# Where three bins of transposes stand in TensorE's queue among the next unit's scores

**Trace summary.** One profiled execution on the slowest core, in us unless ns is written; L12 is line 12 of the kernel. 1 busy time (PEld: TensorE's weight loads), 2 busy tenths in 40 slices (PEclk: granted clock), 3 DMA queues, 4 the chain that ended last, 5 costly groups with the idle time before them and its releaser, 6 DMA issues.

```text
span 786.3 us, 10640 instructions
## 1 busy us (share of the span) xinstructions
PE 624.4 (79%) x3513; PEld 360.5 (46%) x3513; DVE 641.4 (82%) x1161; ACT 626.7 (80%) x482; POOL 120.5 (15%) x75
## 2 busy tenths in 40 slices
PE   2636565978897979888889797979788979868997
PEld 1322223544553536354545363636354535455674
DVE  5887998798979697989896969798989796975152
ACT  2223988799979799999997979999999797983631
POOL 2025005000100030103000301020103010304000
PEclk9856556789869799798986979979898697987999
DMA  4004330000000000000000000000000000000000
GB/s 111 0 0 51 84 107 28 14 14 14 14 15 14 14 15 13 14 13 13 13 13 13 13 10 17 9 18 12 15 13 13 0 1 0 1 1 1 1 25 30
DMA packets 13561, 15.08 MB, mean 19 GB/s; under 512 B 2400, under 2 KB 7904, under 8 KB 13536
## 3 DMA queue, kind: packets, MB, share of 16 engines
q1 hardware_dynamic: 12528, 14.23, 7.0%
q10 hardware_dynamic: 1008, 0.53, 0.3%
HBM read 9.50 MB, written 4.19 MB: 17 GB/s over the span
## 4 chain that ended last, share of the span: by engine, by line
PE 41%; ACT 26%; issue 16%; DVE 15%; DMA 1%; SPq 1%; ACTq 0%; DVEq 0%
PE PS L862 14%; ACT X L410 11%; PE PS L845 7%; ACT Z L411 7%; PE PS L870 6%; DVE Z L620 4%; PE PS L886 4%; DVE Z L633 3%; ACT PT L420 3%; PE PS L848 2%; ACT Z L406 2%; ACT L410 2%; ACT L449 1%; PE PS L928 1%; PE PS L939 1%
## 5 line engine op out<-in xcount | busy, mean ns | idle before, releaser
L620 DVE TENSOR_SCALAR_CACHE_REDUCE Z<-PS 128x512 f32<-128x512 f32 (+3 forms) x384 | 195.1, 554 | 67.1 <-PE PS L848 61.8
L862 PE MATMUL PS<-ident,Z 128*128 128x128 f32 x1152 | 202.7, 305 | 43.1 <-ACT PT L420 43.1
L420 ACT ACTIVATE PT<-PS 128x512 f32<-128x512 f32 x288 | 163.6, 602 | 67.8 <-PE PS L870 61.7
L862 PEld LDWEIGHTS PS<-ident,Z 128*128 128x128 f32 x1152 | 157.0, 159 | 81.3 <-ACT PT L420 42.8
L629 DVE TENSOR_TENSOR Z<-Z,X 128x4616 f32<-128x4616 f32 x32 | 178.6, 5588 | 0.0
L845 PE MATMUL PS<-Ks,Qs 64*128 64x512 bf16 (+3 forms) x384 | 147.8, 415 | 25.9 <-DVE Z L620 21.4
L633 DVE TENSOR_TENSOR Z<-Z 128x4616 f32<-128x4616 f32 x32 | 158.6, 4960 | 0.0
L311 POOL TENSOR_TENSOR Dg<-nident,Z 128x1024 bf16<-128x1024 f32 x32 | 70.0, 2188 | 534.4 <-DVE Z L633 534.4
L886 PE MATMUL PS<-PT,Vg 128*18 128x512 f32 (+7 forms) x768 | 110.3, 615 | 42.1 <-DVE yS L640 42.1
L410 ACT ACTIVATE X<-Z,mhalf 128x4616 f32<-128x4616 f32 x32 | 132.3, 4136 | 12.8 <-DVE Z L624 12.6
L411 ACT ACTIVATE Z<-Z,phalf 128x4616 f32<-128x4616 f32 x32 | 132.1, 4128 | 0.0
(11 more groups left out here) (131 smaller groups left out, 358.3 us busy)
## 6 DMA issues: line engine op xcount, KB each, us to landing
Qs<-qk_parts SPq DMA_DIRECT2D x56, 48.0 KB
Ks<-qk_parts SPq DMA_DIRECT2D x56, 48.0 KB
qk_parts<-Z SPq DMA_DIRECT2D x6, 256.0 KB, 3.9
qk_parts<-PT SPq DMA_DIRECT2D x6, 256.0 KB, 3.2
xres<-in_L_attn_x SPq DMA_DIRECT2D x4, 256.0 KB, 5.6
out<-X SPq DMA_DIRECT2D x4, 256.0 KB, 2.3
Qs<-qk_parts SPq DMA_DIRECT2D x28, 32.0 KB
Ks<-qk_parts SPq DMA_DIRECT2D x28, 32.0 KB
```

Of the source, the lines that this page charges most:

```text
L420: nc.scalar.activation(PT[:, u % 2, k, :], PS[:, T0 + k % NTB, :], ACT.Exp, scale=-SIGMA).then_inc(p_ready, 1)
L620: nc.vector.tensor_scalar(Z[:, u, own:own + w], PS[:, Z0 + i % NZB, 0:w], ONE_EPS, None, ALU.max, ALU.min, accum_out=Z[:, u, col:col + 1]) ...
L862: mm(PS[:, bank, o:o + P], Z[:, u, OFF[t] + jt * P:OFF[t] + (jt + 1) * P], ident[:], is_transpose=True, start=(o == 0), stop=True, skip_gr ...
```

**Old kernel.**

- Time, median of 3 runs: 788.6 us (784.01 to 789.07)
- Profiled execution: time and span: 786.3 us
- TensorE matmul (PE) busy: 624.4 us (79%)
- VectorE (DVE) busy: 641.4 us (82%)
- ScalarE (ACT) busy: 626.7 us (80%)
- GpSimd (POOL) busy: 120.5 us (15%)
- ACT L420 (exponentials): idle before them: 67.8 us, of it 61.7 us for PE L870
- PE L862 (transposes): idle before them: 43.1 us, for ACT L420
- DVE L620 (clamps): idle before them: 67.1 us, of it 61.8 us for PE L848

**Computes.**

```python
neg_inner = einsum('bhie,bhje->bhij', tq, tk) - einsum('bhid,bhjd->bhij', sq, sk)
dist = arccosh(maximum(neg_inner, 1.0 + 1e-07))
scores = -dist ** 2 / sqrt(D)                 # causal mask, D = 8
attn = softmax(scores, axis=-1) * spike_mask
y = einsum('bhij,bhjd->bhid', attn, v)
```

**Change tried.** The first three bins of the second unit of a pair follow the scores with the indices 5, 7 and 9 (of 0 to 11) in place of 2, 4 and 6. The list is used in one place, in `pe_step`; the operations are the same.

```diff
 EXPS = 6
-BIN_AFTER = (2, 4, 6)
+BIN_AFTER = (5, 7, 9)
```

**After the run.** Change in run time: -3.7%.

The changed kernel took 758.46 us (median of 5 executions, 752.19 to 759.77), the kernel before 788.22 us (5 executions, 780.26 to 789.07): a ratio of 0.9627, 95% interval 0.9576 to 0.9678. The profiled execution after is the shortest of its five (752.19 us, span 750.4), so its profile overstates the gain by some 6 us.

A forecast was written before the change was run, and what follows sets the result against it. ScalarE was taken to set the pace; seven low-clock steps at 1.2 us (8.4 us) and seven full-clock steps at most 0.35 us (2.4 us) gave 10.8 us, from 788.6 to 777.8 us. Predicted 778 us, range 766 to 789 us.

The forecast's parts named there:

- The gap would be used by scores 3 to 5: In TensorE's 1.18 us idle time before bin 0, scores 3 to 5 go out; score stream and bin 3 end about 1.2 us earlier.
- Full-clock steps would give back their wait of 0.35 us at most: In seven full-clock steps, ScalarE's wait among the second unit's exponentials gives back at most 0.35 us each, 2.4 us together.
- the sum: Predicted gain on the path: 8.4 us from low-clock steps and 2.4 us from full-clock steps, together 10.8 us.
- the term: The full-clock part of the predicted gain: seven steps at most 0.35 us each, 2.4 us.
- Low-clock steps would give back 1.2 us each, seven times: In seven low-clock steps, scores and bin 3 behind them end 1.2 us earlier, 8.4 us together.
- The rival, that a busier TensorE would be clocked down: Four full-clock steps fall to low clock, 4.1 us each, 16.4 us against 10.8 us won: about 794 us; no separate chance given.
- 770 us or below if steps come back to full clock: Opposite of the slowdown case: low-clock steps returning to full clock would bring the kernel to 770 us or below.

**Why the prediction was wrong.**

A step is one round of the kernel's pipeline, from one load of ScalarE's logarithm and exponential table to the next; the trace has fourteen whole ones. In each, TensorE writes the twelve pieces of a unit's scores, numbered from 0, with three bins (groups of transposes) among them and six behind.

The main cause of the measured outcome is TensorE's clock. With the bins behind scores 2, 4 and 6 TensorE stood still for 1.18 us or more in eleven of fourteen steps, waiting for an exponential to free a PSUM bank. In seven of them the granted clock fell from 1.00 to 0.50, within that pause or up to 1.4 us behind it, while TensorE put out the scores and transposes that ScalarE waits for. Such a step took 41.4 to 43.8 us, one at full clock 37.35 us at best. The change puts three scores into that pause. The number that shows the cause: with the old order kept and the pause partly filled by seven unused matmuls the kernel took 758.6 us, the change 758.5 us, the kernel before 784.6 and 788.2 us beside them (ratios 0.968 and 0.963, with intervals that overlap).

- **The gap would be used by scores 3 to 5, and what stands behind them would come 1.2 us earlier: right.** After the change TensorE waits for that exponential in one step of fourteen. In full-clock steps whose scores start equally early they end 13.4 to 13.9 us behind the table load in place of 15.2 us, and the first of the six bins behind them starts at 14.6 in place of 15.1 us, in time for ScalarE. The wait itself moved: in seven steps TensorE stands still for 1.2 to 1.3 us behind the scores, where ScalarE does not wait for it, and in six of them the clock stayed at 1.00.
- **Full-clock steps would give back their wait of 0.35 us at most: right for that wait, and small either way.** Two steps that had no other wait went from 37.35 us to 36.98 us, with ScalarE's wait gone. Five of the seven also waited 0.5 to 1.1 us ahead of the first unit's exponentials, which the sum left out; the seven together shrank by 3.4 us where the term had 2.4 us.
- **Low-clock steps would give back 1.2 us each, seven times: wrong, and this term failed.** It held the clock fixed and took the pause for its length alone. Six of the seven, those among the first thirteen steps, shrank by 26.1 us together (255.3 to 229.2 us), where 1.2 us each make 7.2 us. Five of the seven came out at full clock. Five low stretches are left among the scores after the change, and they cost less: ScalarE idled 0.0 to 3.8 us in such steps, where it was 4.2 to 6.5 us. The one with the clock at 0.63 over its first 7.24 us lost 2.40 us, the one with 0.62 before lost 5.67 us; there the low clock ended before the last six bins, which ran at 1.00 in place of 0.69.
- **The rival, that a busier TensorE would be clocked down, had the sign wrong.** Three of the seven steps that had kept the clock did lose it after the change, but they idled 0.60, 0.00 and 2.40 us where the rival put 4.1 us on each, and more steps came back than fell. A kernel that keeps the new order, holds score 3 back for as long as the old pause and adds twenty unused matmuls in the wait ran at 750.4 us; with TensorE idle in that wait it took 798.2 us. More work there kept the clock up. The Trainium skill, in "TensorE: Matmul & The Clock Gate", Part 1, says: "the default state is throttled, and activity releases the throttle." These two runs agree: a mean granted clock of 0.854 with the work and of 0.768 without. The same page of the Trainium skill, in its section on a second failure mode, psum-queue depth-cycling, tells of a kernel whose short idle times between groups of matmuls made the clock swing. This case agrees: with the bare wait of 1.25 us the clock fell in every one of the fourteen steps, to 0.51 over the 10 us behind it in the one looked at, and was back at 1.00 ahead of the next scores; with the twenty matmuls in the wait it was 1.00 among the scores in every step.
- **"770 us or below if steps come back to full clock" was named as the better side,** but it was not in the sum, and the range ended at 766 us. It was what happened.

What stays open: why the same pause of 1.18 us let the clock fall in some steps and not in others, why it does less behind the scores than among them, and why a kernel stays in one pattern once it is there. A pause is not the only way either: in one step after the change the clock fell among the scores with no pause of TensorE above 0.2 us there. A pause of about 0.8 us gave 757 to 761 us in the old order and 762 to 790 us in the new order with score 3 held back. Seven matmuls just behind the pause, which stayed whole, also won 11 us (774.4 us). So it is shown that filling TensorE's idle time among the scores keeps the clock, not how the pause and the work around it are weighed.

**What to carry to other kernels.**

Before pricing a short wait of TensorE by its length, look at the granted clock in it and in the microseconds behind it: if it falls there in some steps, the wait costs what the stretch loses at half clock, here 4 to 6 us for a pause of 1.2 us. Give TensorE work that is ready (the next scores) before work whose buffer is still held. To test whether the clock is the cause, fill the pause with unused matmuls and leave the order alone. A small reordering can also go the other way: with two of the three bins moved and the pause kept, the kernel took 802.2 us, 17.6 us more than before.

**What the runs showed of the hardware.**

- Unused work in a wait made a kernel faster: with score 3 held back, twenty extra matmuls ahead of the wait brought it from 798.15 to 750.43 us. That median is below the change's own 758.46 us too, but their ratios to the kernel before, 0.9575 and 0.9627, have intervals that overlap, so that part is not shown.
- The clock's two levels come in lasting patterns. With a bare wait in front of score 3 a step took 40.90 to 40.97 us twelve times in a row, each with the low clock at the same place; with seven matmuls added one trace has steps of 37.93 us and then steps of about 40.95 us.
- A low clock elsewhere in the step is nearly free. In the kernel with the pause filled in the old order the 17.6 us from the end of a step's exponentials to the next table load were at 0.71 to 0.81 in nearly every step, and most steps took 37.34 us to 38.17 us: ScalarE is in its square roots then and waits for nobody.
- A pause of the same length can leave the clock alone elsewhere. With all nine exponentials of the first unit ahead of the first logarithm, TensorE stood still for 1.2 to 1.3 us behind the scores in nine steps in a row, and the clock stayed at 1.00 before and behind it.
